# Paged attention stage: two weight sets split step by step, token parts and mask rows through DRAM, k_rot on GpSimd

## The diff under test

There are two sets of buffers for wq and wo, with the low part written over the loaded weights. From group 1 on, the weights of the next group are split in rows 1 to 4, one chunk of wq and one of wo for each row; in group 0 wo is split so, and wq all in row 6. All of wq_lo is on VectorE, all of wo_lo on GpSimd. The parts of xs are made in group 0 only, stored in DRAM, and loaded from there for each step of the later groups. The mask is stored once in DRAM, and its row is loaded, broadcast to all partitions, in each step. The product k_rot moves from VectorE to GpSimd.

```diff
-        wq_in = at("wq_in", 180224, [P, C, QKV], F32)
-        wo_in = at("wo_in", 192512, [P, QH, H], F32)
+        wq_in = [at("wq_in0", 180224, [P, C, QKV], F32), at("wq_in1", 32768, [P, C, QKV], F32)]
+        wo_in = [at("wo_in0", 192512, [P, QH, H], F32), at("wo_in1", 53248, [P, QH, H], F32)]
         v_in = [at("v_in0", 200704, [P, KC - 1, D], F32), at("v_in1", 202752, [P, KC - 1, D], F32)]
...
-        wqh, wql = pair("wq", 20480, 32768, [P, C, QKV])
-        woh, wol = pair("wo", 45056, 53248, [P, QH, H])
+        wq = [pair("wq0", 20480, 180224, [P, C, QKV]), pair("wq1", 4096, 32768, [P, C, QKV])]
+        wo = [pair("wo0", 45056, 192512, [P, QH, H]), pair("wo1", 139264, 53248, [P, QH, H])]
...
-        xs = pair("xs", 84992, 87040, [P, C, S])
+        xs_of = [pair("xs_even", 64768, 66816, [P, C, S]), pair("xs_odd", 84992, 87040, [P, C, S])]
...
+        mask_rows = nc.dram_tensor("mask_rows", (B, KEYS), BF16, kind="Internal").ap()
+        xs_rows = nc.dram_tensor("xs_rows", (B, P, 2, C, S), F32, kind="Internal").ap()
...
+        def loads_of_xs(n):
+
+            return (n // 2 - 3) * 32 if isinstance(n, int) else (n - B) // 2 * 32 + 32
+
+        def pieces(g, b):
+
+            if is_step(g, G - 1):
+                return [], []
+            if isinstance(b, int):
+                return (range(C), []) if is_step(g, 0) and b == B - 2 else ([], [])
+            return [] if is_step(g, 0) else [b - 1], [b - 1]
...
+            def load_mask(b, u, n=None):
+                if n is not None:
+                    sp.wait_ge(s_s[QH - 1], n - 1)
+                sp.dma_start(row_mask[u][:], mask_rows[one(b)].to_broadcast([P, KEYS])).then_inc(s_rmd[u], 16)
+
+            def load_xs(b, u, n):
+                sp.wait_ge(s_q, n - 1)
+                sp.dma_start(f32(xs_of[u][0][:]),
+                             xs_rows[one(b), :, 0].rearrange("o p c s -> (o p) c s")).then_inc(s_xsd[u], 16)
+                sp.dma_start(f32(xs_of[u][1][:]),
+                             xs_rows[one(b), :, 1].rearrange("o p c s -> (o p) c s")).then_inc(s_xsd[u], 16)
+
+            def store_xs(b, pair_of):
+                sp.wait_ge(s_xsl, b + 1)
+                for k in range(2):
+                    sp.dma_start(xs_rows[one(b), :, k].rearrange("o p c s -> (o p) c s"), f32(pair_of[k][:])).then_inc(s_xst, 16)
...
+            sp.wait_ge(s_mask, B + 1)
+            sp.dma_start(mask_rows.rearrange("b n -> (b n)").unsqueeze(0), mask[0:1].rearrange("p b n -> p (b n)")).then_inc(s_mst, 16)
+            sp.wait_ge(s_mst, 16)
+            sp.wait_ge(s_r1, 2 * C)
+            load_mask(0, 0)
+            load_mask(1, 1)
+            store_xs(0, xs0)
+            store_xs(1, xs_of[1])
+            sp.wait_ge(s_page[1], (B - 2) * NPP * 16)
+
+            def group(g, w):
+                last = is_step(g, G - 1)
                 if not last:
-                    wait_wq(sp, g + 1)
-                    load_wq(g + 1)
-                sp.wait_ge(s_page[1], (B - 2) * NPP * 16)
+                    if is_step(g, 0):
+                        sp.wait_ge(s_xst, 64)
+                    else:
+                        sp.wait_ge(s_q, g * B)
+                    load_wq(g + 1, 1 - w)
+                    sp.wait_ge(s_wo, g * B + 1)
+                    load_wo(g + 1, 1 - w)
                 with sp.Fori(1, B // 2) as p:
                     for u in (0, 1):
                         b = sp.snap(p * 2 + u)
-                        load_kv(g, b, u, sp.snap(g * B + b))
+                        n = sp.snap(g * B + b)
+                        load_kv(g, b, u, n)
+                        load_mask(b, u, n)
+                        if is_step(g, 0):
+                            store_xs(b, xs_of[u])
+                        else:
+                            load_xs(b, u, n)
                 if not last:
-                    n = sp.snap(g * B + B)
-                    load_kv(g + 1, 0, 0, n)
-                    load_kv(g + 1, 1, 1, sp.snap(n + 1))
-                    wait_wo(sp, g + 2)
-                    load_wo(g + 1)
+                    if is_step(g, 0):
+                        sp.wait_ge(s_xst, 32 * B)
+                    for u in (0, 1):
+                        n = number(sp, g * B + B + u)
+                        load_kv(g + 1, u, u, n)
+                        load_mask(u, u, n)
+                        load_xs(u, u, n)
 
...
+                form_wait(gp)
+                if not is_step(n, 0):
+                    gp.wait_ge(s_knt, n)
+                gp.wait_ge(s_ks, n + 1)
+                gp.tensor_scalar(k_rot[:], k_sum[:], rstd[:, QH:QH + 1], 1.0, ALU.mult, ALU.mult).then_inc(s_kr, 1)
...
-                if is_step(n, G * B - 1):
-                    return
-                xs_lo(number(gp, i + 2), shifted(b, 2))
-                if is_row(b, B - 2):
-                    split_wq(g + 1)
-                if is_row(b, 0):
-                    split_wo(g + 1)
+                if is_step(g, 0) and not (isinstance(b, int) and b >= B - 2):
+                    xs_lo(number(gp, i + 2), shifted(b, 2), xs_of[u])
+                split_wo(g + 1, 1 - w, pieces(g, b)[1])
 
...
-                elif not is_step(n, G * B - 1):
-                    xs_hi(number(act, n + 1), shifted(b, 2))
-                    if is_row(b, B - 2):
-                        split_wq(g + 1)
-                if is_row(b, 0):
-                    act.wait_ge(s_wo, n)
-                    split_wo(g, g + 1)
+                if is_step(g, 0) and not (isinstance(b, int) and b >= B - 2):
+                    if not is_row(b, 0):
+                        act.wait_ge(s_xst, n * 32 - 32)
+                    act.wait_ge(s_q, n - 1 + 1)
+                    xs_hi(number(act, n + 1), shifted(b, 2), xs_of[u])
+                in_wq, in_wo = pieces(g, b)
+                if is_step(g, 0) and is_row(b, B - 2):
+                    act.wait_ge(s_xsl, B)
+                split_wq(g + 1, 1 - w, in_wq)
+                split_wo(g + 1, 1 - w, in_wo)
 
...
-            split_wq(0, WQ_VECTOR)
+            split_wq(0, 0, range(C))
...
-            def finish_key(n):
-                dve.wait_ge(s_ks, n + 1)
-                dve.wait_ge(s_pow, n + 1)
-                dve.tensor_scalar(k_rot[:], k_sum[:], rstd[:, QH:QH + 1], None, ALU.mult).then_inc(s_kr, 1)
...
-            def mask_of(n, b, u):
-                dve.tensor_copy(row_mask[u][:], mask[:, one(b), :].rearrange("p o n -> p (o n)")).then_inc(s_rm, 1)
...
-                if is_row(b, B - 1) and not last:
-                    split_wq(g + 1, WQ_VECTOR[2:])
...
-                    dve.wait_ge(s_s[QH - 1], n)
-                    mask_of(n, shifted(b, 1), 1 - u)
...
-                    if c == 2 and not last:
-                        finish_key(n)
...
-                elif is_row(b, B - 2) and not is_step(n, G * B - 1):
-                    split_wq(g + 1, WQ_VECTOR[:2])
-                if is_row(b, 0):
-                    split_wo(g + 1, WO_VECTOR)
+                split_wq(g + 1, 1 - w, pieces(g, b)[0])
...
+                next_xs = xs_of[1 - u]
+                next_w = 1 - w if is_row(b, B - 1) else w
+                if not last:
+                    if is_row(b, B - 1):
+                        pe.wait_ge(s_wql, (g + 2) * C)
+                    if is_step(g, 0) and not is_row(b, B - 1):
+                        pe.wait_ge(s_xsl, n + 1)
+                    else:
+                        pe.wait_ge(s_xsd[1 - u], loads_of_xs(n))
...
-                wait_wo(pe, g + 1 if is_row(b, 0) else g + 2)
-                project_out()
+                pe.wait_ge(s_wol, g * QH + QH)
+                project_out(1 - w if is_row(b, 0) and not is_step(g, 0) else w)
...
```

More of the change, by code:

```diff
@@ L136, in cond_resid_kernel @@
         gateT = at("gateT", 172032, [P, T], F32)
-        xs0 = pair("xs0", 176128, 178176, [P, C, S])
+        xs0 = pair("xs0", 32768, 34816, [P, C, S])
         rope = at("rope", 122880, [P, B, 4, D], F32)
@@ L144, in cond_resid_kernel @@
         acc = at("acc", 163840, [P, B, H], F32)
-        wq_in = at("wq_in", 180224, [P, C, QKV], F32)
-        wo_in = at("wo_in", 192512, [P, QH, H], F32)
+        wq_in = [at("wq_in0", 180224, [P, C, QKV], F32), at("wq_in1", 32768, [P, C, QKV], F32)]
+        wo_in = [at("wo_in0", 192512, [P, QH, H], F32), at("wo_in1", 53248, [P, QH, H], F32)]
         v_in = [at("v_in0", 200704, [P, KC - 1, D], F32), at("v_in1", 202752, [P, KC - 1, D], F32)]
         k_in = [at("k_in0", 204800, [P, L], F32), at("k_in1", 206848, [P, L], F32)]
-        kT_raw = at("kT_raw", 64000, [P, L], F32)
+        kT_raw = at("kT_raw", 62720, [P, L], F32)
         junk = at("junk", 208896, [P, QH + 1, D], F32)
-        wqh, wql = pair("wq", 20480, 32768, [P, C, QKV])
-        woh, wol = pair("wo", 45056, 53248, [P, QH, H])
+        wq = [pair("wq0", 20480, 180224, [P, C, QKV]), pair("wq1", 4096, 32768, [P, C, QKV])]
+        wo = [pair("wo0", 45056, 192512, [P, QH, H]), pair("wo1", 139264, 53248, [P, QH, H])]
```

(133 more changed lines are left out.)

## The computation

```python
x = x + L0(x)      # gated MLP with a low-rank adapter per batch row
x = x + L1(x)      # dense layer with routed low-rank experts
# L2: paged attention, B = 8 batch rows, S = 128 tokens, HID = 512, D = 128
q = rope(rmsnorm(x @ Wq.T))   # 32 heads
k = rope(rmsnorm(x @ Wk.T))   # 8 heads, each serves 4 query heads
v = x @ Wv.T
k_all = concat([k_cache[block_table], k], 1)   # 512 cached keys + 128 new ones
v_all = concat([v_cache[block_table], v], 1)
scores = where(valid, q @ k_all.T * SCALE, -1e30)
x = x + softmax(scores) @ v_all @ Wo.T
x = x + L3(x)      # one weight matrix per batch row
```

## The kernel as it stood

| | |
|---|---|
| median of 3 runs | 1449.52 us (1447.09 to 1450.23) |
| profiled execution, its time / its span | 1449.48 / 1447.8 us |
| TensorE matmuls, busy | 1398.8 us (97%) |
| TensorE weight loads, busy | 1204.7 us (83%) |
| VectorE | 1082.0 us (75%) |
| ScalarE | 819.9 us (57%) |
| GpSimd | 789.6 us (55%) |
| TensorE's share of the chain that ended last | 81% |
| mean granted TensorE clock | 0.987 |

### One profiled run, no edit

One profiled execution on the slowest core, in us unless ns is written; L12 is line 12 of the kernel. 1 busy time (PEld: TensorE's weight loads), 2 busy tenths in 40 slices (PEclk: granted clock), 3 DMA queues, 4 the chain that ended last, 5 costly groups with the idle time before them and its releaser, 6 DMA issues.

```text
span 1447.8 us, 25763 instructions
## 1 busy us (share of the span) xinstructions
PE 1398.8 (97%) x7744; PEld 1204.7 (83%) x7744; DVE 1082.0 (75%) x2370; ACT 819.9 (57%) x1690; POOL 789.6 (55%) x892
## 2 busy tenths in 40 slices
PE   7999999899999999999999999999999999999998
PEld 6888877788888888888888888878888888888886
DVE  4544324888788878878888888887888888888877
ACT  4644211566666656656665666566666666566564
POOL 0333146366656665665665556566555666566643
PEclk9999999999999999999999999999999999999999
DMA  7666675111131113112211221122112111211214
GB/s 182 210 224 214 214 267 157 59 32 35 30 102 29 29 36 95 29 36 57 73 29 29 58 72 29 29 58 72 29 33 76 50 36 29 58 30 29 80 59 175
DMA packets 186235, 114.76 MB, mean 79 GB/s; under 512 B 140374, under 2 KB 176855, under 8 KB 180951
## 3 DMA queue, kind: packets, MB, share of 16 engines
q1 hardware_dynamic: 182102, 80.76, 21.2%
q0 software_dynamic: 4096, 33.56, 6.7%
HBM read 112.19 MB, written 35.65 MB: 102 GB/s over the span
## 4 chain that ended last, share of the span: by engine, by line
PE 81%; DVE 9%; issue 4%; POOL 2%; ACT 2%; SPq 1%; DMA 1%; DVEq 0%; ACTq 0%; POOLq 0%
PE ps L1189 23%; PE ps L1191 22%; PE ps L1190 22%; PE ps L1440 9%; PE ps L1379 2%; DVE prob L1114 1%; DVE wq_lo L833 1%; DVE pT_lo L833 1%; PE ps L1206 1%; DMA b_in<-in_b_up 1%; POOL rstd L538 1%; DVE w_lo L833 1%; ACT prob L790 1%; POOL prob L577 1%; DVE k_sum L1062 0%
## 5 line engine op out<-in xcount | busy, mean ns | idle before, releaser
L577 POOL TENSOR_SCALAR prob<-prob,row_inv 128x640 f32<-128x640 f32 x256 | 209.2, 830 | 261.7 <-DVE row_inv L1122 257.7
L790 ACT ACTIVATE prob<-prob,neg_max 128x640 f32<-128x640 f32 x256 | 212.5, 830 | 146.1 <-DVE neg_max L1114 146.1
L599 ACT ACTIVATE pT_hi<-ps 128x512 fp32r<-128x512 f32 x320 | 170.7, 603 | 202.8 <-PE ps L1440 198.9
L1114 DVE CUSTOM_DVE_ANT_0 prob<-ps,row_mask,neg_scale 128x640 f32<-128x640 f32 x256 | 222.9, 881 | 52.8 <-PE ps L1191 48.9
L833 DVE TENSOR_TENSOR pT_lo<-ps,pT_hi 128x512 fp32r<-128x512 f32 x320 | 201.8, 680 | 3.6 <-ACT pT_hi L599 3.6
L1189 PE MATMUL ps<-kT_hi,qT_hi 128*128 128x320 f32 x512 | 163.7, 320 | 28.8 <-DVE neg_max L1114 27.5
L1440 PE MATMUL ps<-ident,prob 128*128 128x128 f32 x1280 | 173.7, 275 | 3.0 <-POOL prob L577 1.8
L1189 PE MATMUL ps<-wq_hi,xs_hi 128*128 128x256 f32 (+1 forms) x512 | 175.1, 342 | 0.5
L1440 PEld LDWEIGHTS ps<-ident,prob 128*128 128x128 f32 x1280 | 146.6, 140 | 33.9 <-POOL prob L577 17.2
L1190 PE MATMUL ps<-wq_lo,xs_hi 128*128 128x256 f32 (+1 forms) x512 | 174.5, 341 | 0.0
L1191 PE MATMUL ps<-wq_hi,xs_lo 128*128 128x256 f32 (+1 forms) x512 | 173.9, 340 | 0.0
(11 more groups left out here) (229 smaller groups left out, 3402.7 us busy)
## 6 DMA issues: line engine op xcount, KB each, us to landing
kv_rows<-in_kv POOLq DMA_DIRECT2D x128, 256.0 KB, 4.5
k_in<-kv_rows SPq DMA_DIRECT2D x256, 64.0 KB, 2.3
v_in<-kv_rows SPq DMA_DIRECT2D x64, 256.0 KB, 2.7
wq_in<-in_wq SPq DMA_DIRECT2D x8, 1536.0 KB, 6.6
w_in<-in_w SPq DMA_DIRECT2D x9, 1024.0 KB, 5.4
wo_in<-in_wo SPq DMA_DIRECT2D x8, 1024.0 KB, 6.0
w_up_in<-in_w_up SPq DMA_DIRECT2D x10, 512.0 KB, 3.5
w_dn_in<-in_w_dn SPq DMA_DIRECT2D x4, 704.0 KB, 4.2
```

Of the source, the lines that this page charges most:

```text
L577: gp.tensor_scalar(prob[:, h, :], prob[:, h, :], row_inv[:, h:h + 1], 1.0, ALU.mult, ALU.mult).then_inc(s_pn, 1)
L599: return act.activation(out, in_, ACT.Copy)
L790: act.activation(prob[:, h, :], prob[:, h, :], ACT.Exp, bias=neg_max[:, h:h + 1], scale=-1.0, accum_out=row_sum[:, h:h + 1]).then_inc(s_e, 1)
L1114: dve.tensor_tensor_reduce(out=prob[:, h, :].rearrange("p (k n) -> p k n", k=2), in0=ps[:, bank:bank + 2, 0:KHALF], in1=row_mask[u][:].rea ...
```

## A guess before measuring

The prediction took TensorE to bound the attention loop. From 1449.5 us it took off 44 for bursts and added 2 for pieces, 4 for group 0, 3 for the start and 27 for the xs wait: 1441.5, say 1442 us, range 1422 to 1459.

## Timing with the edit

New time over old: 1.0188, so slower.

The changed kernel took 1475.11 us (median of 4 runs, 1473.21 to 1482.79), against 1449.88 us before (4 runs): a ratio of 1.0188, 95% interval 1.0149 to 1.0227. It is slower by 25 us; whether by more or less than 2% the interval leaves open. The profiled execution took 1476.43 us, its span is 1474.8 us, and its mean granted TensorE clock is 0.973, for 0.987 before.

What follows compares the result with a forecast made beforehand.

Steps and rivals of the forecast that it cites:

- that term of the sum: Groups 1 to 6: TensorE waits for xs behind SyncE's in-order queue, 4.5 us per group, 27 us added.
- The stated worst case for this term: Groups 1 to 6: xs lands the full 6.4 us late in each, 38 us; part of the case ending near 1465 us.
- a landing at 6 and one at 10.8: xs behind the wo load: little over 6 us if transfers overlap (1.6 late), near 10.8 otherwise (6.4 late).
- 4.4 us for each MB: SyncE's loads: transfer rate from wo alone landing after 6.0 us and a 256 KB load after 2.7.
- the seven bursts at the groups' edges: VectorE's weight splitting at seven group edges: removing it saves 6.3 us per group, about 44 us.
- Group 0's burst: Group 0: all of wq is still split in one step, 4 us added.
- The start: Kernel start: GpSimd does all of wo and VectorE all of wq, 3 us added.
- The regular xs loads: Regular xs loads, apart from the new wait: over 5 us to spare.
- That a wq piece fits in a step: Four steps per group: a 1.55 us wq piece on VectorE mostly fits, 2 us charged in all.
- The reason given: VectorE gives up the mask copy and k_rot, whose waits for GpSimd cost 58.7 us over 47 steps, 1.25 us each.

## Looking back

### Why the prediction was wrong

The prediction was 1442 us, 8 faster; the kernel became 25 us slower. It named the mechanism that decided the case, and charged it less than half of what it cost: that term of the sum is the step that failed. Beside it the prediction missed a loss of 8 us at two jumps back.

**The main cause, mis-sized.** SyncE issues all transfers in order, and from group 1 on it stops in the first row of a group until the output projection is done, so the xs of row 2 comes late and TensorE waits. This step of the prediction held. Its size did not: 4.5 us in each of six groups, 27 us in all, where the steps that hold the wait are 9.5 to 11.0 us longer than their neighbours, 61 us in all, 34 more than the term. With row 2's loads issued ahead of that wait and of wo, and nothing else changed, the kernel took 1418.3 us instead of 1475.1. The stated worst case for this term, 38 us, was too low as well. In group 2 TensorE came to the wait 4.5 us after the projection, as predicted (4.4), but xs landed 11.6 us after wo's issue, where the term's 4.5 us was picked between a landing at 6 and one at 10.8. The parts that were missing or too small:

- The time to issue. The prediction reasoned from landings and bytes, 4.4 us for each MB. But seven transfers stand between wo and the second half of xs, and from wo's issue to that of xs 6.3 us passed (in group 2), more than the 4.4 us in which TensorE gets there. The trace before showed 1.92 us for the four k transfers of a step. With the wo transfer put behind them and the wait left in front, TensorE still waited 5.9 us in each group, and the six steps were still 50 us too long (1459.4 us). So the late start is the larger part, and the megabyte in front is worth 11 of the 61 us.
- The issue of v and the landing of xs. The v transfer took 1.73 us to issue behind wo and k, and 0.40 behind k alone when wo came later. The second half of xs landed after 5.3 us, not the 2.7 of a 256 KB v load. Most of that is not wo's doing, as this half takes 4.6 us in the median of all its loads in the changed kernel.
- The clock. The waits are 46.9 us in all, 7.8 each. The other 14 of the 61 us come behind them: the granted clock is 0.50, the 1.2 GHz level, in the first 2 us after each of the six waits, and in group 2 in a stretch of 4.0 us, half of which is lost: 2.0 us.
- The place of the wait, which the prediction had right but did not price. The changed TensorE waits for xs ahead of everything in a step, though the scores of the first two heads, 1.75 us of work at the full clock, need no xs. An estimate from that: without this order each wait would be about 1.75 us shorter. No run tried it.

**The gain was right in size, in part by luck.** The prediction took 44 us from the seven bursts at the groups' edges. In groups 1 to 6 a group without wait or jump takes 134.3 us for 141.66 before, 44 us over six groups: 36 from the bursts, and 8 from the other steps being 0.17 us shorter on average (16.79 for 16.96), which was not foreseen. Group 0's burst was given 4 us, and its last step is 3.6 us over a regular one of before. The start was given 3 us, and the first step lost 1.2. Another 1.4 us lie before the first step (283.2 us for 281.8), but they are not shown to be of the change: two kernels that differ from the changed one only in the order of loads behind that point came to it at 281.7 and 284.1 us. The regular xs loads were said to have time to spare, and no wait for one is left once row 2 is in order.

**That a wq piece fits in a step** was charged 2 us and cost nothing: with the wait gone, steps with and without a piece take 16.78 us. The piece was sized at 1.55 us from the kernel before, where single ones took 0.94 to 2.57; here each takes 0.95. The reason given, that VectorE gives up k_rot and its waits for GpSimd, held more strongly than it was put: with k_rot alone put back on VectorE the otherwise repaired kernel took 1444.4 us for 1418.3. Some 20 of these 26 us are in the steps with a piece. Two things meet there, VectorE's wait of 1.24 us for GpSimd before k_rot, and a piece that now starts behind GpSimd's wo piece and takes 1.99 us for 0.95. No run parts the two; steps without a piece, which have the wait alone, are at most 0.4 us longer.

**Missed: the loop body of two groups.** Entering groups 3 and 5, at the jump back, TensorE lost 5.2 and 2.6 us (21.96 and 19.35 us for 16.78) without any transfer of data or other engine to wait for, and there the instruction queue q14 moved 8 packets within 12 us. With row 2's loads first and the eight groups written out as well, these losses went (16.74 and 16.75 us), and the kernel took 1406.0 us for 1418.3; 9.2 of these 12.3 us are in the two steps. The kernel before also jumped back, once for each group, with a body half as long. The first step behind each of its jumps shows no such loss (16.92 to 17.03 us), and its instruction queues moved nothing in the 14 us around any of them.

**Missed: group 0.** Its regular steps are 17.7 us for 16.96, about 0.75 us more, as TensorE now waits for GpSimd's xs_lo before the first matmul of a step and no longer behind two heads of scores: 6.4 us in seven waits. GpSimd's new k_rot is not the reason, as the steps stay at 17.6 to 17.9 us with k_rot back on VectorE. No run took the order of the wait away, so this stays a reading of the trace.

The spans add up: 1.4 us before the first step, 3.4 in group 0, 24.9 in groups 1 to 6 (61.2 + 7.8 - 44.1), -2.7 behind them, 27.0 in all (1474.8 - 1447.8). That is 35 us more than the forecast of 8 less: 34 more for the wait for xs and 8 for the jumps, less 5 that the steps of groups 1 to 7 gained beyond the forecast and 2 by which group 0 and the start came out cheaper.

### What to carry to other kernels

When one engine issues all transfers, a wait in its program delays every later transfer, so put the transfer that must wait for late work behind those that early work needs: here moving one wait and one load behind the loads of one batch row (k, v, mask row, xs) turned 2% slower into 2% faster. Size such a delay from issue to use by adding each issue's time (and more where transfers queue up), the landing of the last transfer as the trace shows it for such transfers, and what the clock takes after the idle time. After widening a loop body, look at the first step behind each jump back.

### What the runs showed of the hardware

- SyncE's time to issue one and the same transfer is not constant. The v load of row 2 took 1.73 us behind 1 MB of wo and four k loads, and 0.40 us behind the four k loads alone; most v loads of the regular steps took 0.40. But the last v load of a group took 1.1 to 2.2 us with no megabyte shortly ahead of it, so wo is not the only cause.
- After a wait of 7.3 to 9.2 us TensorE's granted clock was 0.50 (1.2 GHz) in its first 2 us of work, in all six cases.
- The jump back to a loop body of two groups of eight steps cost TensorE 2.6 to 5.2 us in the changed kernel, 4.5 to 4.7 us with row 2's loads ahead of wo, 2.5 to 6.5 us over all four kernels with this loop, and nothing with the groups written out; the inner loops over two rows show no such loss (16.78 us for each step). The Trainium skill's page "Runtime: NRT & Kernel Launch", section "Instruction fetch mechanics", says that a taken branch to a target outside the current window of instructions stops the engine until a transfer has fetched it; these traces agree, with 8 packets of the instruction queue beside the loss of 5.2 us and none at the shorter jumps of the kernel before, which lost nothing.
- VectorE's wq_lo and GpSimd's wo_lo, which each read two SBUF operands, hold each other up: the one that starts first, by 0.13 or 0.19 us, takes its usual time (0.95 or 1.29 us), and the other 1.99 or 1.92. Moving a 0.3 us operation from one engine to the other changed which one it is.
